# First-image prologue of a fused attention block, rebuilt: A starts on the first weights, bias sums on TensorE, B's product among T's products

### What does this kernel compute?

```python
# x (16, 512, 32, 32); group norm over 32 groups; one head of attention over 1024 positions
hn = group_norm(x, gamma, beta)
q, k, v = split(einsum('bchw,oc->bohw', hn, qkv_w) + qkv_b, 3, axis=1)   # each (16, 1024, 512)
attn = softmax(einsum('bnc,bmc->bnm', q, k) / sqrt(512))
out = einsum('bnm,bmc->bnc', attn, v)
return x + einsum('bchw,oc->bohw', out, proj_w) + proj_b
```

### What was edited?

A's product no longer waits for the constants that GpSimd makes, only for its weights, and its four tiles lie in other banks. The small loads of the biases and gamma are issued after the first weights, and x is loaded ahead of the output weights. The maximum of A is taken tile by tile; the maximum of the bias vector has a reduction of its own, and only T's scale waits for it. The sums of weights with the bias vectors (`tile_sums` into `vec`) become small matmuls with the bias vector as moving operand. B's product is cut into four tiles: one ahead of T, two between T's products, one behind T. The sums E and the quarters of T of image 0 are written to free parts of other buffers instead of over x, so that x of image 1 is loaded by the sync queue during T. B's maximum, scale and split, the key columns (`g_columns`) and the output bias of image 0 move from the prologue into the body of image 0. For every image, T's sums are made in another order, and S waits for five low parts of T at its start, the sixth and the seventh later. The diff, cut to its core:

```diff
+    T_ORDER = (D11, M1, M2, D12, D21, M3, M4)
     S_PROD = 28
...
+        first_e = [sp_half[:, 2 * i:2 * i + 2, :] for i in range(4)]
+        first_t = [pt32[:, i:i + 2, :] for i in (3 * CT, 3 * CT + 2, CT, CT + 2)]
+        E_AT = {E2: 0, E1: 1, E4: 2, E3: 3}
+        T_AT = {D11: 0, M1: 1, M2: 2, D12: 3, M4: 0, D21: 1, M3: 3}
+
+        def is_first(bn):
+            return bn[0] is None and bn[1] == 0
+
+        def e_place(bn, e):
+            return (first_e if is_first(bn) else places)[E_AT[e]]
+
+        def t_place(bn, o):
+            return (first_t if is_first(bn) else places)[T_AT[o]]
...
         @block.sync
         def _(sp_eng):
-            with nc.allow_non_contiguous_dma(reason="gamma, a value per partition"):
-                sp_eng.dma_start(gam[:, :], gamma.rearrange("(t p) -> p t", p=P)).then_inc(gamma_in, 16)
             for o in range(CT):
                 sp_eng.dma_start(w_qkv[0][:, o, :], w_parts[0][:, o, :]).then_inc(wqk_in[o], 16)
                 sp_eng.dma_start(w_qkv[1][:, o, :], w_parts[1][:, o, :]).then_inc(wqk_in[o], 16)
-            sp_eng.dma_start(w_p, proj_w.rearrange("(t p) c -> p t c", p=P)).then_inc(wp_in, 16)
             for c in range(CT):
                 sp_eng.dma_start(xs[:, c, :], x_d[0][:, c, :]).then_inc(x0_in[c], 16)
+            sp_eng.dma_start(w_p, proj_w.rearrange("(t p) c -> p t c", p=P)).then_inc(wp_in, 16)
             sp_eng.dma_start(w_qkv[2], w_parts[2]).then_inc(wv_in, 16)
+
+            sp_eng.wait_ge(e_done, 4)
+            sp_eng.wait_ge(gp_step, CT)
+            sp_eng.dma_start(xs[:, :, :], x_d[1]).then_inc(x_in, 16)
...
-            g.partition_all_reduce(amr[:, :], am[:, :], P, bass.bass_isa.ReduceOp.absmax).then_inc(absmax, 1)
-
+            g.partition_all_reduce(amr[:, 0:1], am[:, 0:1], P, bass.bass_isa.ReduceOp.absmax).then_inc(absmax, 1)
+            pool.wait_ge(am_ready, 2)
+            g.partition_all_reduce(amr[:, 1:2], am[:, 1:2], P, bass.bass_isa.ReduceOp.absmax).then_inc(absmax, 1)
...
+            act.wait_ge(wqk_in[0], 32)
+            with nc.allow_non_contiguous_dma(reason="biases and gamma, a value per partition"):
+                act.dma_start(qkvb[:, :], qkv_b.rearrange("(t p) -> p t", p=P)).then_inc(qkvb_in, 16)
                 act.dma_start(gam_row, gamma.partition_broadcast(P)).then_inc(gamma_in, 16)
+                act.dma_start(gam[:, :], gamma.rearrange("(t p) -> p t", p=P)).then_inc(gamma_in, 16)
                 act.dma_start(projb[:, :], proj_b.rearrange("(t p) -> p t", p=P)).then_inc(projb_in, 16)
 
...
+            def b_scaled(t):
+                act.wait_ge(set_full, 2 * CT + t + 1)
+                av(bt32[:, t, :], bank[W_BANK[t]][:, :], ACT.Copy, scale=gam[:, t:t + 1]).then_inc(bt_read, 1)
+
             b0 = (None, 0)
-            act.wait_ge(consts, 3)
             act.wait_ge(gamma_in, 32)
             for t in range(CT):
                 act.wait_ge(set_full, CT + t + 1)
-                av(w_pt[:, t, :], bank[(5, 6, 0, 1)[t]][:, :], ACT.Copy).then_inc(wpt_read, 1)
+                av(w_pt[:, t, :], bank[t][:, :], ACT.Copy).then_inc(wpt_read, 1)
+            for c in range(2):
+                x_norm(b0, c)
+                x_high(b0, c)
             act.wait_ge(a_scale, 1)
             av(ah[:, 0:2, :, :].rearrange("p q k n -> p (q k) n"), at32[:, :, C2:C], ACT.Copy,
                scale=sc[:, 0:1]).then_inc(ah_done, 1)
-            av(ah[:, L22, :, :], at32[:, 2:4, 0:C2], ACT.Copy, scale=sc[:, 0:1]).then_inc(ah_done, 1)
             act.wait_ge(am_comb, 1)
             av(ah[:, 3:7, :, :], am32, ACT.Copy, scale=sc[:, 0:1]).then_inc(ah_done, 1)
-            for c in range(CT):
+            av(ah[:, L22, :, :], at32[:, 2:4, 0:C2], ACT.Copy, scale=sc[:, 0:1]).then_inc(ah_done, 1)
+            for c in range(2, CT):
                 x_norm(b0, c)
                 x_high(b0, c)
-            for t in range(CT):
-                act.wait_ge(set_full, 2 * CT + t + 1)
-                av(bt32[:, t, :], bank[(2, 3, 5, 6)[t]][:, :], ACT.Copy, scale=gam[:, t:t + 1]).then_inc(bt_read, 1)
-            for n in range(4):
+            b_scaled(0)
+            e_high(b0, 0)
+            b_scaled(1)
+            t_q3(b0, 0)
+            t_q3(b0, 1)
+            for n in range(1, 4):
                 e_high(b0, n)
-            t_stage(b0)
+            b_scaled(2)
+            act.wait_ge(t_scale, 1)
             for j in range(2):
-                t_f(b0, M2, j)
-                t_f(b0, D12, j)
-            for n in range(7):
+                t_f(b0, D11, j)
+                t_f(b0, M1, j)
+                t_base(b0, j)
+            t_high(b0, 0)
+            t_f(b0, M2, 0)
+            t_f(b0, D12, 0)
+            t_high(b0, 1)
+            t_f(b0, M2, 1)
+            t_f(b0, D12, 1)
+            for n in range(2, 7):
                 t_high(b0, n)
-            load_x(nxt(b0))
-            act.wait_ge(b_scale, 1)
-            av(bh[:, :, :], bt32, ACT.Copy, scale=sc[:, 2:3]).then_inc(bh_done, 1)
+            b_scaled(3)
...
+                if is_first(b):
+                    act.wait_ge(b_scale, 1)
+                    av(bh[:, :, :], bt32, ACT.Copy, scale=sc[:, 2:3]).then_inc(bh_done, 1)
...
-            dve.wait_ge(beta_in, 32)
+            dve.wait_ge(beta_in, 16)
             bias_dots(0)
-            tile_sums(vec[:, 0, :], w_qkv[1], 0, vec_ready)
             bias_dots(1)
-            tile_sums(vec[:, 1, :], w_qkv[0], 1, vo_ready)
+            dve.wait_ge(qkvb_in, 16)
+            bias_whole(slice(0, 2 * CT))
             link(v.tensor_tensor(prod[:, :], bt[:, 0:CT], bt[:, CT:2 * CT], ALU.mult))
-            v.tensor_reduce(prod1[:, :], prod[:, :], axis=AX.X, op=ALU.add).then_inc(vo_ready, 1)
+            v.tensor_reduce(prod1[:, :], prod[:, :], axis=AX.X, op=ALU.add).then_inc(vec_ready, 1)
             for i in range(2 * CT):
                 stats(b0, i)
             dve.wait_ge(stat_step, 1)
...
-            dve.wait_ge(at_read, CT)
-            link(v.tensor_reduce(am[:, 0:1], at32, axis=AX.XY, op=ALU.max, apply_absolute_value=True))
-            dve.wait_ge(vec_full, 1)
-            link(v.tensor_tensor(ta[:, :], ps_va, gam[:, :], ALU.mult))
-            v.tensor_reduce(am[:, 1:2], ta[:, :], axis=AX.X, op=ALU.max, apply_absolute_value=True).then_inc(am_ready, 1)
+                dve.wait_ge(at_read, t + 1)
+                v.tensor_reduce(am4[:, t:t + 1], at32[:, t, :], axis=AX.X, op=ALU.max,
+                                apply_absolute_value=True).then_inc(am_step, 1)
+            dve.wait_ge(am_step, CT)
+            v.tensor_reduce(am[:, 0:1], am4[:, :], axis=AX.X, op=ALU.max).then_inc(am_ready, 1)
             norm_b(b0)
+            norm_c(b0)
...
-            powers(slice(0, 1), s0[:, 0:1], A_TOP)
...
+            v.tensor_single_scalar(sc[:, 0:1].bitcast(i32), s0[:, 0:1].bitcast(i32), 0x7F800000,
+                                   ALU.bitwise_and).then_inc(a_scale, 1)
+            x_low(b0, 0)
+            x_low(b0, 1)
+            dve.wait_ge(ah_done, 1)
+            v.scalar_tensor_tensor(out=al[:, 0:2, :, :].rearrange("p q k n -> p (q k) n"), in0=at32[:, :, C2:C],
+                                   scalar=sc[:, 0:1], in1=ah[:, 0:2, :, :].rearrange("p q k n -> p (q k) n"),
+                                   op0=ALU.mult, op1=ALU.subtract).then_inc(a_split, 1)
+            dve.wait_ge(vec_full, 1)
+            link(v.tensor_tensor(ta[:, :], ps_va, gam[:, :], ALU.mult))
+            v.tensor_reduce(am[:, 1:2], ta[:, :], axis=AX.X, op=ALU.max, apply_absolute_value=True).then_inc(am_ready, 1)
+            dve.wait_ge(ah_done, 2)
+            v.scalar_tensor_tensor(out=al[:, 3:7, :, :], in0=am32, scalar=sc[:, 0:1], in1=ah[:, 3:7, :, :],
+                                   op0=ALU.mult, op1=ALU.subtract)
+            dve.wait_ge(ah_done, 3)
+            v.scalar_tensor_tensor(out=al[:, L22, :, :], in0=a22, scalar=sc[:, 0:1], in1=ah[:, L22, :, :],
+                                   op0=ALU.mult, op1=ALU.subtract).then_inc(a_split, 1)
+            x_low(b0, 2)
+            x_low(b0, 3)
+            link(v.reciprocal(si[:, 0:1], sc[:, 0:1]))
+            dve.wait_ge(absmax, 2)
...
-            v.tensor_tensor(ft[:, :], sc[:, 1:2], si[:, 0:1], ALU.mult).then_inc(a_scale, 1)
-            norm_c(b0)
+            v.tensor_tensor(ft[:, :], sc[:, 1:2], si[:, 0:1], ALU.mult).then_inc(t_scale, 1)
+            link(v.tensor_tensor(gw[:, :], ps_gw, gam[:, :], ALU.mult))
+            link(v.tensor_scalar(gw[:, :], gw[:, :], sc[:, 1:2], None, ALU.mult))
+            v.tensor_scalar(gc[:, :], ps_prod, sc[:, 1:2], None, ALU.mult).then_inc(t_scale, 1)
+            for n in range(4):
+                e_sum(b0, n)
+            t_sow(b0, 0)
+            e_low(b0, 0)
+            t_sow(b0, 1)
+            for n in range(1, 4):
+                e_low(b0, n)
+            for c in range(CT):
+                key_bias(b0, c)
             dve.wait_ge(wv_in, 16)
             bias_dots(2)
-            dve.wait_ge(wpt_read, CT)
```

(179 more changed lines are left out.)

48 lines of the change are left out of this document (16 added, 32 removed).

### Where does the old version spend its time?

How to read it: one execution, slowest core, us unless ns; L and a number is a source line. 1 busy time by engine, 2 the same in 40 slices (tenths; PEclk the granted TensorE clock), 3 DMA queues, 4 the chain that set the end, 5 groups by cost and what they waited for, 6 DMA issues and landing times.

```text
span 1976.0 us, 24874 instructions
## 1 busy us (share of the span) xinstructions
PE 1918.8 (97%) x8810; PEld 873.0 (44%) x8810; DVE 1334.8 (68%) x2178; ACT 1064.0 (54%) x1469; POOL 4.0 (0%) x12
## 2 busy tenths in 40 slices
PE   6579999999999999999999999999999999999999
PEld 3234444444444444444444444444444444444444
DVE  7767586675868667586775768667576866757542
ACT  2447274573737548373664827457372744837352
POOL 0000000000000000000000000000000000000000
PEclk9789999999999999999999999999999999999999
DMA  4014315153350614334061532505234161533315
GB/s 160 0 43 82 131 33 149 33 103 113 65 149 13 153 50 91 123 61 128 27 154 60 86 129 43 139 33 115 101 72 142 23 152 40 97 117 65 92 42 122
DMA packets 316847, 174.33 MB, mean 88 GB/s; under 512 B 273440, under 2 KB 273440, under 8 KB 316704
## 3 DMA queue, kind: packets, MB, share of 16 engines
q1 hardware_dynamic: 306416, 140.54, 30.5%
q10 hardware_dynamic: 10288, 31.99, 4.5%
HBM read 71.84 MB, written 33.55 MB: 53 GB/s over the span
## 4 chain that ended last, share of the span: by engine, by line
PE 95%; DVE 3%; issue 1%; DMA 0%; ACT 0%; POOL 0%; DVEq 0%; POOLq 0%
PE bank L987 15%; PE bank L989 15%; PE bank L988 15%; PE bank L1099 11%; PE bank L1100 11%; PE bank L1101 11%; PE bank L1049 6%; PE bank L1048 6%; PE bank L1047 6%; PE bank L1118 1%; DMA xs<-in_x 0%; DVE ll L700 0%; DVE st L572 0%; DVE xl L616 0%; DVE gacc L644 0%
## 5 line engine op out<-in xcount | busy, mean ns | idle before, releaser
L1099 PE MATMUL bank<-pt,uh 128*128 128x512 f16 x1024 | 388.0, 379 | 1.5 <-DVE ul L686 1.5
L1101 PE MATMUL bank<-pt,ul 128*128 128x512 f16 x1024 | 388.1, 379 | 0.0
L1100 PE MATMUL bank<-pt,uh 128*128 128x512 f16 x1024 | 388.1, 379 | 0.0
L415 ACT ACTIVATE ob<-ob,obias 128x512 f32<-128x512 f32 x128 | 87.1, 722 | 280.5 <-DMA ob<-in_x 229.9
L745 DVE SCALAR_TENSOR_TENSOR sp<-sp,psc 128x1024 f16<-128x1024 f32 x96 | 121.6, 1282 | 135.5 <-ACT sp L410 135.4
L752 DVE SCALAR_TENSOR_TENSOR ob<-bank,cu,ob 128x512 f32<-128x512 f32 x128 | 95.0, 742 | 158.5 <-PE bank L1101 158.4
L989 PE MATMUL bank<-eh,ll 128*128 128x512 f16 x512 | 195.0, 381 | 0.0
L987 PE MATMUL bank<-eh,lh 128*128 128x512 f16 x512 | 194.9, 381 | 0.0
L988 PE MATMUL bank<-el,lh 128*128 128x512 f16 x512 | 194.8, 381 | 0.0
L1047 PE MATMUL bank<-bh,xh 128*128 128x512 f16 x512 | 194.0, 379 | 0.0
L1048 PE MATMUL bank<-bl,xh 128*128 128x512 f16 x512 | 194.0, 379 | 0.0
(11 more groups left out here) (152 smaller groups left out, 2826.9 us busy)
## 6 DMA issues: line engine op xcount, KB each, us to landing
ob<-in_x SPq DMA_DIRECT2D x128, 256.0 KB, 3.4
out<-ob SPq DMA_DIRECT2D x128, 256.0 KB, 2.3
xs<-in_x ACTq DMA_DIRECT2D x15, 2048.0 KB, 9.5
sp<-in_L_conv_qkv_w SPq DMA_DIRECT2D x8, 256.0 KB, 7.1
xs<-in_x SPq DMA_DIRECT2D x4, 512.0 KB, 11.8
pt<-sp SPq DMA_TRANSPOSE x96, 4.6
sp<-in_L_conv_proj_w SPq DMA_DIRECT2D x1, 1024.0 KB, 10.5
sp<-in_L_conv_qkv_w SPq DMA_DIRECT2D x1, 1024.0 KB, 14.4
```

Source lines behind the costliest of these rows:

```text
L1099: mm(dst, uh[:, mt, w], pt[:, mt, m], start=(mt == 0), stop=False)
L1100: mm(dst, uh[:, mt, w], pt[:, MT + mt, m], start=False, stop=False)
L1101: ins = mm(dst, ul[:, mt, w], pt[:, mt, m], start=False, stop=(mt == MT - 1))
```

### What were the times without the change?

| | before |
|---|---|
| median of 3 runs | 1976.1 us (1975.47 to 1976.42) |
| the profiled execution's own time, its span | 1977.78 us, 1976.0 us |
| TensorE busy | 1918.8 us (97% of the span) |
| VectorE busy | 1334.8 us (68%) |
| ScalarE busy | 1064.0 us (54%) |
| chain that ended last | PE 95%, DVE 3%, issue 1% |
| PE busy by fortieths of the span, in tenths | 6579999999... (all others 9) |

### What was expected?

TensorE sets the steady pace, so gains come only earlier, where it idles behind VectorE's serial chain. S starts 22 us earlier; after work returning in S, about 20 us remain: 1956.5 us predicted, range 1950 to 1963.

### Did it help?

Change in run time: -0.56%.

The kernel after takes 1964.65 us (median of 5 runs, 1964.21 to 1966.49) against 1976.15 us (1975.47 to 1977.25): 11.5 us less, a ratio of 0.9944 with a 95% interval of 0.993 to 0.9957. That is faster, as forecast, but 8 us above the 1956.5 that was predicted and outside the range of 1950 to 1963. The profiled execution took 1964.51 us, close to its median; that of before had taken 1.6 us more than its own median, so the spans (1976.0 and 1962.7 us) differ by 13.3 us where the medians differ by 11.5.

What follows compares the result with a forecast made beforehand.

Steps and rivals of the forecast that it cites:

- A's early start: Start of image 0: A need not wait for the masks, so A ends about 6 us earlier.
- leave the path to T: Ahead of T: VectorE's bias sums, bias and key work and B's 2.28 us maximum go; T's first product near 42 us.
- T's first product was put near 42 us, T's end near 72, S near 83: Image 0's prologue: those times, with E's low parts done near 61; S at about 83 instead of 105.6, gaining 22 us.
- What comes back in S: Image 0's S: some 11 us of moved VectorE work precedes the group variances; S resumes near 109 or 110 instead of 129.42.
- should mostly fit beside TensorE: After S resumes: B's low part and the output bias sums, 5 us of VectorE later, should mostly cost TensorE nothing.

### Why was the prediction right in its direction and wrong in its size?

**The main cause of the gain is VectorE's work taken from in front of TensorE's waits on it, so that S of image 0 starts 16.4 us earlier (89.21 us against 105.58).** The kernel got 11.5 us faster (1976.15 to 1964.65 us). With 7.8 us of that work (the key sums and the dots for the output bias) put back ahead of the sums E, and TensorE's order as it was, the kernel lost 5.4 us (1965.35 to 1970.79 us, both with P copied instead of transposed). TensorE again waited 4.63 us before the second half of T's products, the part that reads E, where it had waited 8.62 us in the kernel before, and S started 5.7 us later. Most of the rest of the 16.4 us is read from two rows, and no run undoes it, so that VectorE's work alone brought it is not shown: T's first product starts 5.3 us earlier (54.68 us against 59.97), and S starts 9.7 us after the start of T's last product (79.47 us) instead of 13.7 (91.91 us).

**The early load of image 1's x keeps that gain.** From S's start to its third tile row the kernel after takes 25.0 us against 23.8, although VectorE now does B's maximum, B's scale and the key columns there. With the load put back behind T, VectorE waited 7.87 us for x, this stretch took 30.7 us, and the kernel lost 6.0 us (1965.35 to 1971.39 us, again with P copied).

**A's early start was predicted to end A 6 us earlier; it ended 8.4 us earlier and was worth nothing.** With A's product made to wait for GpSimd's constants again, as before, the kernel took 1964.46 us against 1964.65. The maximum of A was held by the statistics ahead of it on VectorE, which started at 22.5 us in both. What A's early start is worth once the statistics come earlier was not run.

**The step that failed first: the bias sums "leave the path to T", so that T starts near 42 us.** The prediction took these sums of weights with the bias vectors off VectorE and gave them no term on TensorE. They became 33 fp32 products of one column each, 66 instructions, in front of B's first tile and T, and VectorE waits for their result before it can go on with the low parts of A. They took 14.1 us (35.46 to 49.6 us), 213 ns each. With 24 of the 33 left out the kernel took 1959.29 us, 5.4 us less; T's first product started at 44.49 us and S at 83.03 us, where the prediction had put it (83).

**The second: the order of the small loads had no term.** The change issues the load of the bias vector qkv_b (6 KB) behind the first weights, at 6.56 us instead of 1.27. It then took 15.3 us to land instead of 5.7, and VectorE waited 7.6 us for it. The statistics of image 0 stand behind that reader in VectorE's order and began at 22.45 us, only 1.3 us earlier than before, although x had landed by about 16 us (issued by 6.7 us, at most 9.4 us to landing). With qkv_b loaded first again the kernel took 1957.93 us, 6.7 us less; the statistics began at 15.84 us and S at 83.26 us. The Trainium skill, "DMA: Bandwidth & Descriptors", section "Queues, rings and completion order", says that each DMA engine takes turns between the queues that have work for it, a packet at a time. The run with qkv_b loaded first fits that: its load landed at 8.5 us and that of the gamma row, issued at 6.07 us, at 12.6 us, while the sync queue's loads went on landing until 22.7 us. No run here shows the turns themselves, nor why the same 6 KB took 15.3 us behind the weights and 7.2 us ahead of them.

**T's first product was put near 42 us, T's end near 72, S near 83: measured 54.7, 80 and 89.2.** The two terms above made T late. Either one alone, made smaller or taken away, brings S to 83 us and the time within 1.4 to 2.8 us of the predicted 1956.5; both together were not run. Behind its first product T was shorter than the forecast: it ran without waits, as forecast, but in 25.0 us instead of 30, and S followed 9.5 us after T's end instead of 11. So of the 12.7 us by which T's first product was late, 6.2 were left at S.

**What comes back in S was right.** The prediction said that the work moved into S would hold the group variances, so that TensorE waits and S resumes 26 to 27 us after its start; TensorE waited 5.75 us for them, and it took 25.0 us. The moved work was put at some 11 us and took 9.6 (98.88 to 108.44 us). With the variances put ahead of that work the kernel took 1960.53 us, 4.1 us less.

**That the low part of B and the output bias sums "should mostly fit beside TensorE" was nearly right.** Of the 15.2 us gained at S's third tile row 13.0 are left from O of image 0 on: 2.2 us went to four small products for the output bias (0.8 us, 160.60 to 161.41) and, as far as the rows show, to short waits in S and T. The step from 13.0 to the 11.5 us between the medians comes from the profiled execution of before, which was 1.6 us above its median.

### What carries over to other kernels?

When work moves from one engine to another, give it a price and a place in the new engine's order: 33 tiny products cost 14 us on TensorE, at the lower of its two clock levels, and the next long product stood behind them. When a tiny load is put back for a big one, follow who reads it first: everything that stands behind that reader in its engine's order waits as well, here the statistics of a whole image. And a start that comes earlier (A by 8 us) is worth only what the last of the other inputs leaves of it.

### What did the runs show of the hardware?

The 66 instructions of the column products kept TensorE busy without a gap for 14.2 us, and the granted clock stayed at 0.50, 1.2 GHz, through all of it. It had fallen in the stretch ahead (0.58 over 27.8 to 35.4 us), in which TensorE was busy for 3.3 of 7.6 us, after a wait of 4.1 us. It rose during B's first tile, which came next: the weight loads there fell from 0.34 to 0.20 us at 52.95 us.

```profile
52.10 0.34 PEld L1244 LDWEIGHTS bank<-pt,sp 128*128 128x128 f32 x1 [0.52 <-issue]
52.95 0.20 PEld L1244 LDWEIGHTS bank<-pt,sp 128*128 128x128 f32 x1 [0.52 <-issue]
```

In the kernel before the same kind of product, directly behind B's product, ran at 1.00 (2.4 GHz): 18 instructions took 2.06 us (52.47 to 54.53 us), 114 ns each, against 213 ns here. The Trainium skill, "TensorE: Matmul & The Clock Gate", section "What's actually happening", says that the gate is set by how busy TensorE has been recently. Taken by the profile's busy time, the trace of these products does not agree: a stretch without a gap stayed at the lower level, and the measurement decides. What the gate counts as busy no run here shows.
